# Graph attention with residual and layer norm: one input load issued two steps earlier, in front of the adjacency load

## The diff under test

SyncE issues the load of `x_turn` in step 4 of a batch instead of step 6, and in front of that step's adjacency load instead of behind it; it still waits for the transposes of the batch before, the second half of which TensorE makes in step 5. Apart from that the two semaphores `stored` start at 16, so that the wait of GpSimd on them needs no condition.

```diff
+            for slot in range(2):
+                sp.sem_inc(stored[slot], 16)
             sp.dma_start(a_sb[:, 0:1], a_0).then_inc(a_loaded, 16)
...
+                n = s // TB + 2
+                if s % TB == G and n < B:
+                    sp.wait_ge(xT_ready, due(r, 2 * BATCHES, 2 * n))
+                    own_turn(sp, r, sp_turn)
+                    sp.dma_start(x_turn[:], x_b[index(r, BATCHES, n)]).then_inc(x_turn_loaded, 16)
                 if s % 2 == 0 and s + RA < T:
                     sp.wait_ge(masked_ready, due(r, PERIOD, s + 2))
...
-                n = s // TB + 2
-                if s % TB == TB - 2 and n < B:
-                    sp.wait_ge(xT_ready, due(r, 2 * BATCHES, 2 * n))
-                    own_turn(sp, r, sp_turn)
-                    sp.dma_start(x_turn[:], x_b[index(r, BATCHES, n)]).then_inc(x_turn_loaded, 16)
...
-                sp.wait_ge(stored[slot], 16 * (LAST_G // 2))
+                sp.wait_ge(stored[slot], 16 * (LAST_G // 2) + 16)
...
-                if g >= 2:
-                    pool.wait_ge(stored[b], due(r, 8 * GROUPS, 16 * (g // 2)))
+                pool.wait_ge(stored[b], due(r, 8 * GROUPS, 16 * (g // 2) + 16))
...
-                dve.wait_ge(stored[slot], 16 * (g // 2))
+                dve.wait_ge(stored[slot], 16 * (g // 2) + 16)
```

## The program it belongs to

```python
def _edge_scores(h, a_k):
    e = jnp.einsum('bid,bjd->bij', h * a_k[:, 0], h)
    return jax.nn.leaky_relu(e, negative_slope=LEAKY_SLOPE)
...
scores = jnp.where(adj == 1, e_0, NEG_INF)
...
alpha = jax.nn.softmax(scores, axis=-1)
return jnp.einsum('bij,bjd->bid', alpha, h)
...
x = _layernorm(x + _L0_gnn_ref(x, adj, ...), axis=-1)
```

## Baseline

| what | value |
|---|---|
| median of 3 runs | 281.38 us (279.69 to 282.42) |
| the profiled execution's own time | 280.32 us |
| its span | 278.5 us |
| TensorE matmul busy | 258.7 us, 93% |
| VectorE / ScalarE / GpSimd busy | 83% / 77% / 64% |
| DMA | 46.41 MB, mean 167 GB/s |
| chain that ended last | PE 59%, DMA x_turn 14%, DVE 11%, ACT 7%, issue 6% |

### One profiled run, no edit

One profiled execution on the slowest core, in us unless ns is written; L12 is line 12 of the kernel. 1 busy time (PEld: TensorE's weight loads), 2 busy tenths in 40 slices (PEclk: granted clock), 3 DMA queues, 4 the chain that ended last, 5 costly groups with the idle time before them and its releaser, 6 DMA issues.

```text
span 278.5 us, 5491 instructions
## 1 busy us (share of the span) xinstructions
PE 258.7 (93%) x1533; PEld 204.0 (73%) x1533; DVE 230.7 (83%) x606; ACT 213.8 (77%) x384; POOL 178.5 (64%) x258
## 2 busy tenths in 40 slices
PE   7968998999899997999999998999989999999990
PEld 6747776888677885778678786778758877778780
DVE  1889877897989888898888969798888978997565
ACT  3487978887897977888778977979678888877610
POOL 1368661826819777496938879297866969292563
PEclk9998999999999999999999999999999999999997
DMA  5999455044665555646754556844555458010113
GB/s 151 328 364 351 165 201 179 2 154 155 221 206 184 170 158 172 211 151 191 226 169 104 170 169 216 264 151 156 182 163 183 155 184 258 8 41 0 38 30 87
DMA packets 34422, 46.41 MB, mean 167 GB/s; under 512 B 1632, under 2 KB 26208, under 8 KB 34400
## 3 DMA queue, kind: packets, MB, share of 16 engines
q1 hardware_dynamic: 34400, 46.14, 51.0%
HBM read 41.95 MB, written 4.19 MB: 166 GB/s over the span
## 4 chain that ended last, share of the span: by engine, by line
PE 59%; DMA 14%; DVE 11%; ACT 7%; issue 6%; SPq 1%; DVEq 0%; ACTq 0%
DMA x_turn<-in_x_dram 14%; PE turned L533 13%; PE mix L556 12%; PE S L509 11%; PE S L517 6%; PE mix L561 4%; PE mix L560 3%; PE mix L559 3%; DVE masked L803 3%; DVE masked L792 3%; PE aux L481 2%; ACT probs L702 2%; PE aux L592 2%; ACT probsT_hi L712 1%; ACT u_hi L683 1%
## 5 line engine op out<-in xcount | busy, mean ns | idle before, releaser
L356 POOL TENSOR_SCALAR adj_sb<-adj_sb 128x1024 f32<-128x1024 int32 x64 | 73.9, 1155 | 17.9 <-DMA adj_sb<-in_adj_dram 13.0
L533 PE MATMUL turned<-ident,probs 128*128 128x128 f32 x512 | 77.7, 275 | 2.4 <-ACT probsT L712 1.2
L533 PEld LDWEIGHTS turned<-ident,probs 128*128 128x128 f32 x512 | 61.9, 141 | 20.1 <-issue 9.0
L702 ACT ACTIVATE probs<-masked,negmax 128x1024 f32<-128x1024 f32 x64 | 74.1, 1157 | 3.0 <-DVE negmax L803 2.6
L694 ACT COPY leaky<-S 128x1024 f32<-128x1024 f32 (+3 forms) x64 | 41.2, 643 | 27.8 <-PE S L517 20.3
L864 DVE TENSOR_TENSOR probsT_lo<-turned,probsT_hi 128x512 fp32r<-128x512 f32 x64 | 44.0, 687 | 21.4 <-ACT probsT_hi L712 21.0
L556 PE MATMUL mix<-probsT,x_sb 128*128 128x512 f32 x120 | 58.9, 593 | 0.0
L780 DVE SCALAR_TENSOR_TENSOR leaky<-S,leaky 128x1024 f32<-128x1024 f32 (+3 forms) x64 | 47.2, 737 | 11.3 <-ACT leaky L694 11.3
L803 DVE CUSTOM_DVE_ANT_0 masked<-leaky,adj_sb,oldmin 128x896 f32<-128x896 f32 (+6 forms) x56 | 48.9, 874 | 1.3
L712 ACT CAST probsT_hi<-turned 128x512 fp32r<-128x512 f32 x64 | 38.3, 599 | 11.0 <-PE turned L533 10.8
L364 POOL TENSOR_TENSOR u_lo<-u_sb,u_hi 128x512 fp32r<-128x512 f32 x14 | 18.0, 1287 | 43.3 <-ACT u_sb L689 43.2
(11 more groups left out here) (72 smaller groups left out, 374.7 us busy)
## 6 DMA issues: line engine op xcount, KB each, us to landing
adj_sb<-in_adj_dram SPq DMA_DIRECT2D x32, 1024.0 KB, 5.1
x_sb<-in_x_dram SPq DMA_DIRECT2D x8, 512.0 KB, 6.6
out_dram<-normed SPq DMA_DIRECT2D x15, 256.0 KB, 5.3
x_turn<-in_x_dram SPq DMA_DIRECT2D x7, 512.0 KB, 5.9
x_turn<-in_x_dram SPq DMA_DIRECT2D x2, 256.0 KB, 3.2
out_dram<-normed SPq DMA_DIRECT2D x2, 128.0 KB, 2.2
a_sb<-in_L_gnn_a_dram SPq DMA_DIRECT2D x4, 0.5 KB, 7.3
```

Of the source, the lines that this page charges most:

```text
L356: nc.gpsimd.tensor_scalar(mask[:, t % RA], adj_sb[:, t % RA], -1.0, BIG, ALU.add, ALU.mult) \
L533: mm = nc.tensor.transpose(turned[:, half, k * P:(k + 1) * P], probs[:, t % 2, j * P:(j + 1) * P], ident[:])
L702: nc.scalar.activation(probs[:, t % 2], masked[:, t % 2], ACT.Exp, bias=negmax[:, c:c + 1], scale=-1.0, accum_out=rowsum[:, c:c + 1]).then ...
```

## Timing with the edit

Change in run time: -3.3%.

The kernel takes 271.72 us after the change (median of 4 runs, 271.3 to 272.38) against 281.0 us before (4 runs, 279.69 to 282.42): a ratio of 0.9671 with a 95% interval of 0.9617 to 0.9725, which is 7.7 to 10.8 us.

What follows compares the result with a forecast made beforehand. TensorE was taken to bound the kernel, busy 30.74 of 32.00 us in a batch. Removing 7.2 us of waits, with about 1.2 us taken back, gave 281.4 less 6.0 = 275.4 us, range 273.4 to 279.8.

Steps and rivals of the forecast that it cites:

- The way to the other side: SyncE holds step 4's adjacency load until step 5's transposes; late masks stall VectorE, about 282 us; no separate chance given.
- The sum: Over six batches, at most 7.2 us of TensorE's x_turn waits vanish, about 1.2 us returns: 281.4 less 6.0 us.
- Both terms: TensorE's six waits for x_turn, 7.2 us at most to gain, and about 1.2 us taken back by new short waits.
- The second term: VectorE and ScalarE, depending on each other tile by tile, cause new short waits that take about 1.2 us back.

## Review

### Why the prediction was right about the cause and wrong about the size

The main cause of the measured gain is that TensorE, which is busy for all the rest of a batch, no longer waits for the load of x_turn, the buffer of the input that it transposes. A batch took 32.27 and 32.30 us before and takes 30.83 and 30.84 us after, with the same 186 matmuls; moving the load two steps earlier while leaving it behind the adjacency gave 271.29 us, and putting it in front of the adjacency at its old step gave 271.22 us, against 271.72 for both together. The changed waits on the output store, alone, gave 280.78 us, the old time (280.52).

- That TensorE bounds the batch and waits six times for this load: right. After the change it is busy 30.83 of 30.83 us of a batch.
- That the load, issued as soon as its buffer is free and so about 10 us earlier, lands in time in every batch, by some 8.5 us: right, and with more room. It is now issued 14.5 us ahead of its use and lands in 3.6 us, 10.9 us early; that it would land faster than the old 5.9 us was not foreseen. Each half of the change is enough by itself; only 1.4 us were missing.
- The way to the other side, that an adjacency load held back behind it would stall VectorE: this did not happen. SyncE did stand still for the transposes, six times and 24.2 us in all, but the mask's waits for the adjacency on GpSimd are 13.3 us in all, as against 13.0, and the adjacency runs 8 tiles ahead.
- The sum: wrong, and this is the step that failed. It took the idle time counted by the profile, 7.2 us, as "the most that can be had", and took 1.2 us off it for new short waits of the engines on one another: a gain of 6.0 us, to 275.4 us and no lower than 273.4. The gain was 9.3 us.

Both terms were mis-sized. The first, because an idle time in the records begins where the matmul ahead of it ends, and that end lies behind the moment at which the next could have started. TensorE's timeline of the kernel before, at one wait:

```profile
137.56 1.02 PE L556 MATMUL mix<-probsT,x_sb 128*128 128x512 f32 x2
139.85 0.65 PE L481 MATMUL aux<-ident,x_turn 128*128 128x128 f32 x4 [1.26 <-DMA x_turn<-in_x_dram]
```

The two matmuls that began at 137.56 last 1.02 us in the records, but without the wait the next begins 0.86 us after them, as the trace after shows (103.08 to 103.94). So TensorE lost 139.85 - 137.56 - 0.86 = 1.43 us, where the bracket says 1.26; the batch that holds this wait took 32.27 - 30.83 = 1.44 us longer than a batch after. The same difference stands in the batch: 31.02 us busy before, 30.83 after, for the same matmuls. The Trainium skill, "Perfetto Trace Analysis", section "Identifying the Most-Contended Engine", warns that matmul busy time is a poor measure of how near the limit TensorE is, since matmuls are pipelined. The two busy times here, for the same work, bear that out. The prediction also took a stretch of 32.00 us for a batch, where a batch lasted 32.3. That did not harm the 1.26 us left over, since the whole batch, 32.27 us with 31.01 busy, leaves the same; but its batch of 30.8 us for the kernel after came out by luck: the shorter stretch made up for the tail that it counted as busy, and from the whole batch the same working gives 31.0.

The second term, 1.2 us given back in new waits, was nothing: VectorE is busy 27.69 and ScalarE 26.40 of the new 30.83 us, and from 40 to 215 us of the trace after TensorE is busy for 175.00 of 175.00 us.

By the periods the gain is 161.23 less 154.16 = 7.07 us over five batches (44.94 to 206.17 us before, 44.01 to 198.17 after), 1.41 a batch. The sixth wait, the first in time, lies ahead of these: from the first scores of the second batch to 44.94 us are 9.56 us before, and 8.26 after to 44.01, which makes 1.30 more and 8.4 us in all. So the waits were worth 1.2 us more than counted, and the 1.2 us set aside for new ones stayed away. Traces of the other kernels agree: from the first scores of the second batch to the end of the span are 243.1 us before and 243.0 with the changed waits on the store alone, but 234.8 or 234.9 in the changed kernel and with either half of the move alone.

Of the gain, 0.9 us up to the difference of the medians, 9.3, stay unexplained. The start-up differs by as much from trace to trace: those scores begin at 35.38 us before and 35.75 after, but at 34.28 and 34.44 with either half of the change alone. With the load put in front at its old step they begin at 34.44, and the first moved load is issued only at 35.50, so that the move is not the reason there.

### What to carry to other kernels

Where one engine has no idle time but one repeated wait, as here, that wait is worth at least its full length; measure it from the start of the instruction ahead to the start of the one that waited, less the distance of the two in a stretch without the wait, and not by the idle time alone. Take the batch from the same instruction to the same instruction, and compare the busy time of equal numbers of matmuls. A load that is late by a microsecond can be mended by its place in the queue as well as by its time of issue: look at what stands ahead of it before moving it far.

### What the runs showed of the hardware that was not expected

Long waits of TensorE cost more than their length here. With waits of up to 1.4 us (the kernel before) the granted clock stayed at 1.00 in the batches. With six waits of 20.5 us in all, made by issuing the load one tile later, it fell to 0.50 during or behind five of them. The one run of that kernel took 302.59 us, and two batches of it took 74.53 us (length, then busy us of PE, PEld, DVE, ACT and POOL, granted clock, DMA share, GB/s):

```profile
82.28:120.07 37.79, 33.76 (x185) 26.66 (x185) 27.93 (x74) 26.84 (x48) 23.60 (x32) 0.91 0.55 176
120.07:156.81 36.74, 33.48 (x186) 26.38 (x186) 27.93 (x74) 26.78 (x48) 23.52 (x32) 0.92 0.47 151
```

At full clock they would have taken 61.66 us (twice 30.83) plus waits of 4.03 and 3.25 us; TensorE's busy time is 67.24 us, 5.6 us more than 61.66, so that about 13 us were lost for 7.3 us of waiting (most of the 5.6 to the lower clock, 0.3 to the two tails that no wait counts). The Trainium skill, "TensorE: Matmul & The Clock Gate", section "What's actually happening", has a clock gate that follows how busy the array has recently been; the fall during or behind these waits agrees with it.

The same load of 512 KB landed in 3.6 or 3.7 us with the adjacency load behind it, and in 5.9 or 6.3 us with it just in front. Where the adjacency load in front had been issued 5 us before (145.00 and 149.93 us, in the kernel that issued x_turn one tile later), the median was 3.8 us.
